# Weight loads placed two rounds later, and another group order in the last batch of a two-block attention kernel

**Trace summary.** One profiled execution on the slowest core, in us unless ns is written; L12 is line 12 of the kernel. 1 busy time (PEld: TensorE's weight loads), 2 busy tenths in 40 slices (PEclk: granted clock), 3 DMA queues, 4 the chain that ended last, 5 costly groups with the idle time before them and its releaser, 6 DMA issues.

```text
span 291.9 us, 6510 instructions; the slowest of 8 cores (288.0 to 291.9 us)
## 1 busy us (share of the span) xinstructions
PE 257.9 (88%) x2056; PEld 174.6 (60%) x2056; DVE 177.9 (61%) x489; ACT 165.1 (57%) x395; POOL 113.2 (39%) x294
## 2 busy tenths in 40 slices
PE   0684689999999999999999979899999999999863
PEld 0352444656656666666544557888876777776542
DVE  5656266666787767778677345343655876866221
ACT  8154247656567766666656554256546776684510
POOL 4551122144445545445444224500656665445000
PEclk9999599999999999999999999999999999999965
DMA  6319353345444333333322010001213322332000
GB/s 153 139 45 217 85 136 88 99 111 138 125 116 109 88 104 76 87 94 91 88 59 49 3 40 1 2 0 34 70 40 73 70 63 45 83 83 50 27 11 24
DMA packets 37201, 22.00 MB, mean 75 GB/s; under 512 B 7792, under 2 KB 35952, under 8 KB 37168
## 3 DMA queue, kind: packets, MB, share of 16 engines
q1 hardware_dynamic: 37168, 21.59, 30.4%
HBM read 6.00 MB, written 0.66 MB: 23 GB/s over the span
## 4 chain that ended last, share of the span: by engine, by line
PE 60%; DVE 4%; issue 3%; SPq 2%; ACT 2%; DMA 1%; POOL 0%; DVEq 0%; ACTq 0%; POOLq 0%
PE bank L730 6%; PE bank L703 4%; PE bank L719 4%; PE bank L1078 4%; PE bank L1675 3%; PE bank L692 3%; PE bank L1583 2%; PE bank L758 2%; PE bank L1725 2%; PE bank L1600 2%; PE bank L1063 2%; PE bank L1730 2%; PE bank L1622 2%; PE bank L1578 1%; PE bank L1064 1%
## 5 line engine op out<-in xcount | busy, mean ns | idle before, releaser
L569 DVE TENSOR_REDUCE negmax_a<-bank 128x4 f32<-128x512 f32 (+1 forms) x80 | 53.0, 670 | 29.5 <-PE bank L703 28.1
L499 ACT ACTIVATE pT_a<-bank 128x512 f32<-128x512 f32 (+1 forms) x80 | 47.8, 598 | 20.3 <-PE bank L719 19.7
L703 PE MATMUL bank<-kB_a,turned_a 128*128 128x512 f32 (+1 forms) x80 | 39.7, 501 | 6.2 <-DMA kB_a<-turned_a 5.7
L491 ACT ACTIVATE turned_a<-bank 128x512 fp32r<-128x512 f32 (+1 forms) x48 | 24.7, 528 | 36.0 <-PE bank L692 36.0
L730 PE MATMUL bank<-pT_a,vpad_a 128*32 128x128 f32 (+1 forms) x640 | 33.9, 285 | 0.0
L719 PE MATMUL bank<-qB_a,turned_a 128*128 128x512 f32 (+1 forms) x80 | 30.7, 416 | 0.3 <-DMA qB_a<-mT_a 0.3
L703 PEld LDWEIGHTS bank<-kB_a,turned_a 128*128 128x128 f32 x80 | 15.2, 191 | 18.4 <-issue 14.9
L1300 POOL TENSOR_TENSOR k1B_l<-k1d_l,last_pack_sb 96x1024 fp32r<-96x1024 f32 x8 | 15.2, 1894 | 27.6 <-ACT k1d_l L1354 27.6
L730 PEld LDWEIGHTS bank<-pT_a,vpad_a 128*32 128x32 f32 (+1 forms) x640 | 12.7, 108 | 20.7 <-issue 17.5
L122 POOL TENSOR_TENSOR veps<-MV,eps 128x1 f32<-128x1 f32 (+2 forms) x19 | 3.8, 199 | 49.0 <-DVE MV L603 44.2
L1470 DVE TENSOR_REDUCE negmax_l<-bank 128x4 f32<-128x464 f32 (+1 forms) x32 | 20.4, 657 | 3.8 <-PE bank L1618 3.7
(11 more groups left out here) (206 smaller groups left out, 635.5 us busy)
## 6 DMA issues: line engine op xcount, KB each, us to landing
kB_a<-turned_a SPq DMA_DIRECT2D x64, 80.0 KB, 2.2
qB_a<-turned_a SPq DMA_DIRECT2D x64, 80.0 KB, 2.2
qB_l<-qd_l SPq DMA_DIRECT2D x16, 128.0 KB, 2.5
kB_l<-kd_l SPq DMA_DIRECT2D x16, 116.0 KB, 2.4
ff_pack_sb<-in_ff_pack SPq DMA_DIRECT2D x4, 320.0 KB, 3.5
last_pack_sb<-in_last_pack SPq DMA_DIRECT2D x3, 240.0 KB, 2.9
VEC<-in_vectors SPq DMA_DIRECT2D x1, 640.0 KB, 8.0
out<-yt_l SPq DMA_DIRECT2D x8, 80.0 KB, 1.7
```

The costliest lines, as they stand in the source:

```text
L491: act.activation(blocks.turned[:, j % T_BUFS, a:b, :], bank[:, 0:128 * (b - a)].rearrange("p (g n) -> p g n", n=N), ACT.Copy).then_inc(tur ...
L499: act.activation(pT[0:keys(j), n % RING, :], T[n % 2][0:keys(j), :], ACT.Exp, scale=scale).then_inc(p_ready, 1)
L569: dve.tensor_reduce(negmax[:, j % 2, 4 * g:4 * g + 4], src, AX.X, ALU.max, negate=True).then_inc(s_reduced, 1)
L703: pe.matmul(S[n % 2][:, 0:4 * keys(j)], blocks.turned[:, j % T_BUFS, g, :], blocks.kB[:, j % 2, g, :, 0:keys(j)], start=True, stop=True).t ...
```

**Timings so far.**

| what | value |
|---|---|
| time, median of 3 runs | 296.51 us (295.45 to 296.76) |
| the profiled execution's own time | 294.1 us |
| its span, slowest of 8 cores | 291.9 us (288.0 to 291.9) |
| TensorE busy | 257.9 us, 88% of the span |
| VectorE, ScalarE, GpSimd busy | 177.9, 165.1, 113.2 us |
| TensorE busy from 60 to 180 us | 115.69 of 120 us |
| DMA engines' busy share, 12 to 20, 20 to 30, 42 to 60 us | 0.04, 0.93, 0.40 |

**Task.**

```python
x = _attn(h1, h1, q1, k1, v1, o1_w, o1_b, 20) + x
x = _attn(h2, context, q2, k2, v2, o2_w, o2_b, 20) + x
x = (a * gelu(g)) @ ff_w2 + ff_b2 + x            # a, g = split(h3 @ ff_w1 + ff_b1)
# second block, residual = x
hs = _mha(x @ Wq, enc @ Wk, enc @ Wv)             # main branch
ca_hs1 = _mha(ca_q1, residual, residual)          # small branch
ca_hs2 = _mha(ca_hs1 @ Wq, ca @ Wk_ca, ca @ Wv_ca)
out = (hs + ca_hs2) @ Wout + b_out + residual
```

**Change tried.** On SyncE the load of the context and of the cross attention's weights moves from round -2 to round 0, and the five chunks of the feed forward's weights move from rounds -1 to 3 (one each) to rounds 1 to 3 (two, two, one). In the second block's last item, TensorE runs groups 2 and 3 before groups 0 and 1. For that item the small branch's sums and transposes use bank `S[1]` in place of `PV1`, and the output projection uses `S[0]` in place of `TURN`. SyncE issues `maxima1` before `maxima` for that item, and ScalarE and VectorE get drains with orders of their own.

```diff
             def weights_at(i):
-                if i == -2:
+                if i == 0:
                     start.sync_cross(sp)
-                elif -1 <= i < 4:
-                    M.ff_w.load(sp, d, i + 1)
+                elif 1 <= i < 4:
+                    for chunk in range(2 * i - 2, min(2 * i, 5)):
+                        M.ff_w.load(sp, d, chunk)
...
+    def branch1(j):
+        return S[1] if j == LAST else PV1
...
+    def OUT(j):
+        return (S[0] if j == LAST else TURN)[:, 0:D]
+    GROUPS_IN_ORDER = (2, 3, 0, 1)
+    def place(j, n):
+        return 4 * j + (GROUPS_IN_ORDER.index(n) if j == LAST else n)
...
             at(key_blocks, i + 2)
+            if i + 1 == LAST:
+                maxima1(LAST)
             at(maxima, i + 1)
-            at(maxima1, i + 1)
+            if i + 1 != LAST:
+                at(maxima1, i + 1)
...
         def project_main(j):
             pe.wait_ge(hsT_ready, j + 1)
             pe.wait_ge(turned_copied, 3 * min(j + 5, B))
-            if j + 5 > B:
+            if j == LAST:
+                pe.wait_ge(s_reduced, 4 * B)
+            elif j + 5 > B:
                 pe.wait_ge(y_ready, j)
...
         # VectorE
+        def drain():
+            result(LAST - 3)
+            divide1(LAST - 1)
+            less_max2(LAST - 1)
+            result(LAST - 2)
+            divide2(LAST - 1)
+            divide1(LAST)
+            divide(LAST)
+            result(LAST - 1)
+            less_max2(LAST)
+            divide2(LAST)
+            result(LAST)
...
         # TensorE, the last item in drain()
-            scores_turned(i, 0)
-            turn_hs1(i - 1)
-            scores_turned(i, 1)
-            project_main(i - 2)
-            project_last(i - 2)
-            weighted(i, 0)
-            scores_turned(i, 2)
-            scores2(i - 1)
-            weighted(i, 1)
-            scores_turned(i, 3)
-            weighted(i, 2)
-            turn_num(i)
-            weighted(i, 3)
-            turn_p2(i - 1)
-            project_main(i - 1)
-            turn_num1(i)
-            turn_hs(i)
-            project_last(i - 1)
-            turn_hs1(i)
-            scores2(i)
-            project_main(i)
-            turn_p2(i)
-            project_last(i)
+            scores_turned(LAST, 2)
+            scores_turned(LAST, 3)
+            project_main(LAST - 2)
+            turn_hs1(LAST - 1)
+            weighted(LAST, 2)
+            project_last(LAST - 2)
+            scores_turned(LAST, 0)
+            weighted(LAST, 3)
+            scores2(LAST - 1)
+            scores_turned(LAST, 1)
+            weighted(LAST, 0)
+            project_main(LAST - 1)
+            turn_num1(LAST)
+            weighted(LAST, 1)
+            turn_p2(LAST - 1)
+            turn_hs1(LAST)
+            turn_num(LAST)
+            project_last(LAST - 1)
+            scores2(LAST)
+            turn_hs(LAST)
+            project_main(LAST)
+            turn_p2(LAST)
+            project_last(LAST)
```

More of the change, by code:

```diff
@@ L1150, in second_block, with num1, num1T_ps, hs1T_ps @@
     S, T, PV, PV1, TURN, PRJ = M.ps[0:2], M.ps[2:4], M.ps[4], M.ps[5], M.ps[6], M.ps[7]
+    LAST = B - 1
     num, numT_ps, hsT_ps = PV[:, 0:2 * N], PV[:, 256:512], PV[0:LA, 0:2 * N]
-    num1, num1T_ps, hs1T_ps, s2_ps = PV1[:, 0:2 * C], PV1[0:C, 192:448], PV1[0:LA, 0:2 * C], PV1[0:C, 448:480]
-    OUT = TURN[:, 0:D]
+    def branch1(j):
+        return S[1] if j == LAST else PV1
+    def num1(j):
+        return branch1(j)[:, 0:2 * C]
+    def num1T_ps(j):
+        return branch1(j)[0:C, 192:448]
+    def hs1T_ps(j):
+        return branch1(j)[0:LA, 0:2 * C]
+    def s2_ps(j):
+        return branch1(j)[0:C, 448:480]
+    def OUT(j):
[3 more added lines that the diff above has]
+        return 4 * j + (GROUPS_IN_ORDER.index(n) if j == LAST else n)
     QK, KV, xT_ps, maxT_ps = PRJ[:, 0:D + 32], PRJ[0:NE, 192:512], PRJ[0:LA, 0:2 * N], PRJ[0:4 * HL, 0:N]
@@ L1371, in high_halves, with scalar @@
            .then_inc(v_copied, 1)
-    def scalar(act, first_stage, last_stage):
+    def scalar(act, first_stage):
         def exps(j, n):
-            f = 4 * j + n
+            f = place(j, n)
             act.wait_ge(t_done, f + 1)
@@ L1384, in copy_num @@
         def copy_num(j):
-            act.wait_ge(pv_done, 4 * j + 2)
+            act.wait_ge(pv_done, place(j, 1) + 1)
             if j >= 1:
@@ L1390, in copy_num1 @@
         def copy_num1(j):
-            act.wait_ge(pv_done, 4 * j + 4)
+            act.wait_ge(pv_done, place(j, 3) + 1)
             if j >= 1:
                 act.wait_ge(num1_turned, j)
-            act.activation(num1S[:, :], num1, ACT.Copy).then_inc(num1_copied, 1)
+            act.activation(num1S[:, :], num1(j), ACT.Copy).then_inc(num1_copied, 1)
         def copy_hs1T(j):
@@ L1399, in copy_hs1T @@
                 act.wait_ge(s2_done, j)
-            act.activation(hs1T[:, :], hs1T_ps, ACT.Copy).then_inc(hs1T_ready, 1)
+            act.activation(hs1T[:, :], hs1T_ps(j), ACT.Copy).then_inc(hs1T_ready, 1)
         def copy_hsT(j):
@@ L1439, in high_halves_at @@
             high_halves(act, j)
-        stages(order, first_stage, last_stage)
+        def drain():
+            copy_hsT(LAST - 1)
+            copy_p2T(LAST - 2)
+            exps(LAST, 2)
+            exps(LAST, 3)
+            copy_hs1T(LAST - 1)
+            exps(LAST, 0)
+            exp2(LAST - 1)
+            copy_num1(LAST)
+            exps(LAST, 1)
+            copy_p2T(LAST - 1)
+            copy_num(LAST)
+            copy_hs1T(LAST)
+            exp2(LAST)
+            copy_hsT(LAST)
+            copy_p2T(LAST)
+        stages(order, first_stage, LAST)
+        drain()
     def copy_xT(dve, j):
@@ L1459, in low_halves, with vector @@
         dve.tensor_tensor(k1s[:, 64:CAK], QK[:, D:D + 32], k1s[:, 0:32].bitcast(F32), ALU.subtract).then_inc(low_ready, 1)
-    def vector(dve, first_stage, last_stage, between=None):
+    def vector(dve, first_stage, between):
         def reduce_max(j, n):
@@ L1490, in divide1 @@
             dve.wait_ge(num1_turned, j + 1)
-            by_head = num1T_ps.rearrange("p (h c) -> p h c", c=32)
+            by_head = num1T_ps(j).rearrange("p (h c) -> p h c", c=32)
             dve.reciprocal(rec1[:, :].unsqueeze(2), by_head[:, :, DL:DL + 1]).then_inc(rec1_ready, 1)
@@ L1502, in less_max2 @@
                 dve.wait_ge(e2_ready, j)
-            s2 = s2_ps.rearrange("p (n t) -> p n t", t=CA)
+            s2 = s2_ps(j).rearrange("p (n t) -> p n t", t=CA)
             dve.tensor_reduce(max2[:, :], s2, AX.X, ALU.max).then_inc(max2_ready, 1)
@@ L1526, in result @@
                 dve.wait_ge(stored[u], 16 * (j // 2))
-            dve.tensor_tensor(yt[:, u, :], OUT, M.X[:, j, :], ALU.add).then_inc(y_ready, 1)
+            dve.tensor_tensor(yt[:, u, :], OUT(j), M.X[:, j, :], ALU.add).then_inc(y_ready, 1)
         def copy_xT_at(j):
@@ L1667, in weighted @@
                 pe.wait_ge(xpad_copied, j + 1)
-                if j >= 1:
+                if j == LAST:
+                    pe.wait_ge(s_reduced, 4 * B)
+                elif j >= 1:
                     pe.wait_ge(max2_ready, 2 * j)
@@ L1673, in weighted @@
                 else:
-                    to, values, rows, cols = num1, xpad[:, j % 2, 4 * (n - 2) + r, :], N, C
+                    to, values, rows, cols = num1(j), xpad[:, j % 2, 4 * (n - 2) + r, :], N, C
                 last = pe.matmul(to[32 * r:32 * r + 32, cols * (n % 2):cols * (n % 2) + cols], values,
@@ L1687, in turn_num1 @@
             for t in range(2):
-                last = pe.transpose(num1T_ps[:, 128 * t:128 * t + 128], num1S[:, C * t:C * t + C], M.ident[:, :])
+                last = pe.transpose(num1T_ps(j)[:, 128 * t:128 * t + 128], num1S[:, C * t:C * t + C], M.ident[:, :])
             last.then_inc(num1_turned, 1)
@@ L1699, in turn_hs1 @@
             for t in range(2):
-                last = pe.transpose(hs1T_ps[:, C * t:C * t + C], hs1[:, LA * t:LA * t + LA], M.ident[0:C, 0:C])
+                last = pe.transpose(hs1T_ps(j)[:, C * t:C * t + C], hs1[:, LA * t:LA * t + LA], M.ident[0:C, 0:C])
             last.then_inc(hs1_turned, 1)
@@ L1707, in scores2 @@
             for t in range(2):
-                last = pe.matmul(s2_ps, hs1T[:, C * t:C * t + C], fold.wk2[:, j, 32 * t:32 * t + 32], start=(t == 0),
+                last = pe.matmul(s2_ps(j), hs1T[:, C * t:C * t + C], fold.wk2[:, j, 32 * t:32 * t + 32], start=(t == 0),
                                  stop=(t == 1))
@@ L1721, in project_main @@
             pe.wait_ge(turned_copied, 3 * min(j + 5, B))
-            if j + 5 > B:
+            if j == LAST:
+                pe.wait_ge(s_reduced, 4 * B)
+            elif j + 5 > B:
                 pe.wait_ge(y_ready, j)
             for t in range(2):
-                pe.matmul(OUT, hsT[:, j % 2, N * t:N * t + N], wout[:, t, :], start=(t == 0), stop=False)
+                pe.matmul(OUT(j), hsT[:, j % 2, N * t:N * t + N], wout[:, t, :], start=(t == 0), stop=False)
```

(34 more changed lines are left out.)

**Outcome.** Run time went down by 0.85%.

The change takes the kernel from 296.81 us to 294.56 us (medians of 20 runs each). The ratio is 0.9915 with a 95% interval of 0.9887 to 0.9942, so it is faster, by about 2.5 us by the ratio and 2.25 by the medians. 289.0 us was forecast, with a range up to 292.0.

What follows compares the result with a forecast made beforehand. TensorE was taken to bound the kernel between the two changed places, busy 115.69 of 120 us. About 5 us from the start plus 2.5 us from the end made 7.5 us: 296.51 to 289.0 us, range 286.0 to 292.0.

Steps and rivals of the forecast that it cites:

- the loads' term: Start: moving the context, cross weights and feed-forward loads later was to gain about 5 us.
- The sum is about 5 us: Start: TensorE's wait for the second item's keys shrinks about 4.8 us; up to 1 us lost, about as much regained.
- the next limit: Start: VectorE's last maximum of the first item holds the next turn of maxima to about 29 us, costing up to 1 us.
- I count no new wait: Rounds receiving the moved loads: DMA engines 0.40 busy, key copies over half a round ahead, so no added wait.
- should reach the end unchanged: Between start and end: TensorE is the bound, so the start's gain of about 5 us passes through whole.
- At a clock of 0.59: Last item's end: clock stays low for main-branch work before the second scores; the new order still gains 2.5 us.
- should come back: Start, 30 to 42 us: granted clock of 0.72 behind the pause recovers, giving about as much as the up to 1 us lost.
- The strongest way to the other side: Bunched loads delay third to fifth items' keys, some 3 us each round; the drain's orders stall: 298.5 us; slower 0.02.

**Why the prediction was wrong.**

Forecast were 7.5 us, 5 from the loads and 2.5 from the order of the end. Measured were about 2.5 us in all. The order alone brought about 2.0 us (ratio 0.9932) and the loads alone about 1.0 us (0.9966, interval up to 1.0005).

**The main cause of the shortfall is the loads' term: about 1 us or nothing in place of 5.** With the loads moved alone the kernel took 295.12 us against 296.26 us before on the same chip. Between the two kernels with the new order and a held clock, the moved loads made 0.9 us by the medians and nothing by the ratios.

**What kept the changed kernel from more is TensorE's clock in the last 20 us.** On most cores it halved within 2.7 us of the last item's maxima, and the slowest core sets the time. With ten matmuls without use in the waits of the end, and nothing else changed, the clock held on all eight cores to the last result and the kernel took 288.55 us instead of 294.56: 6.0 us less by the medians, and 4.4 us less by the ratios to before (0.9766 and 0.9915).

- *"The sum is about 5 us", for the moved loads: a wait of 4.8 us goes, up to 1 us is taken back at the next limit, and the clock gives about as much.* This step failed. The 4.8 us were read from the slowest core, where the wait was 5.22 us; the eight cores had 2.5 to 5.2 us, 3.9 in the mean. The wait went as forecast: at most 1.1 us were left, and the first item's maxima were copied at 29.5 to 30.4 us where about 29 had been read as the next limit. But two cores had copied them at 29.4 and 29.7 us before, so in the mean they came only 1.7 us earlier (31.7 to 29.9), and the second item's 2.4 us earlier (39.8 to 37.3).
- *"I count no new wait", for the moved loads.* This step failed too. The copies of keys kept their lead, as forecast. But the tiny copies of the second item's maxima were issued behind the same 840 KB and had no such lead: on four cores of the changed kernel TensorE waited 2.3 to 2.7 us for them, and 1.6 us on a fifth. The gain of one round was paid back in the next: the third item's maxima were copied at 48.4 us, in place of 48.5. With the loads moved alone less was paid back, and 1.9 us were left at the fifth item. With the cross weights issued behind those maxima this wait was gone on every core, and a wait of up to 2.4 us came back one item later.
- *The gain of the start "should reach the end unchanged".* With the loads moved alone it did not: of the 1.9 us, 1.0 was left where the last item's end begins. Part of the rest is a slow clock of 3.4 us on two cores near 171 us; the cause of the other part is open.
- *"At a clock of 0.59", which was expected "to stay low": 2.5 us for the end.* The size came near, 2.0 us with the new order alone, but the clock was not the one assumed, so part of the agreement is luck. The old order had been granted the full clock for some 10 us of the last item's end. With the new order the clock fell for good after 2.0 to 2.7 us on five of eight cores, and there the end took 20.3 to 20.6 us against 20.2 before: the order made up for the lost clock and no more. On the two cores that kept the clock for 13 us it took 15.2 and 15.6 us. The mean gain was 1.3 us (20.16 to 18.83). At equal clocks the order is worth more. With the clock held by filling in both, the old order's end took 17.7 us and the new one's 14.6, so 3.0 us. At the lower clock there is one core to compare, in the kernel with the loads moved alone: in the old order, with the clock low from 0.5 us on, its end took 23.8 us. Of the 3.2 us and more to the new order's 20.3 to 20.6 us, its earlier fall explains 1.1 us at most, by an estimate from half the clock over the 1.4 to 2.2 us between the falls.
- *The granted clock behind the start's pause "should come back".* It stayed at the full level from 30 to 42 us on five of eight cores, and fell there near 45 us, behind the new wait. On three the slow stretch near 30 us stayed, although the long wait was gone.
- *The strongest way to the other side*, that bunched loads hold up copies and the drain's orders stall, named the right place at the start with the wrong copy (keys in place of maxima), and took it for a loss where it only ate the gain.

That the filled change lands near the forecast 289.0 us does not bear the forecast out: its sum had 5 us from the loads, where about 1 us or less was measured, and nothing from a clock that is held, which gave 4.4 to 6.0.

On the clock, one line of the Trainium skill (TensorE: Matmul & The Clock Gate, Part 1) says that the monitor's window runs freely and does not begin anew with a kernel, so that the same kernel changes its clock at different points. The traces agree: in one execution, with the same instructions, the fall came between 2.0 and 13.2 us behind the same instruction on different cores. In the three unfilled kernels with the new order the clock fell early on 15 of 24 cores, 1.9 to 2.7 us behind that copy, and on none of them did it come back before the end. With the old order it fell early on 3 of 16 cores: on two before the change, 2.0 and 2.3 us behind the copy and back after 3.4 us, and on one with the loads moved alone, 0.5 us behind it and for good. Up to a fall at 1.9 us or later TensorE's instructions are the same in both orders. Why so many more cores lost the clock with the new order, and why it came back only with the old, was not settled.

**What to carry to other kernels.**

Read a wait from all cores before its removal is priced: here it was 5.2 us on the slowest core and 3.9 in the mean, and its removal made the next step 1.7 us earlier. Price a change in a thin stage at the clock that the stage may be granted after it, not at the one in the profile, and look at every core: when the slowest of eight counts, a gain on some cores is worth little until the clock is held on all. Matmuls without use in TensorE's waits are a cheap trial of that (ten of them gave 4.4 to 6.0 us here). When large loads move behind other work, look for every small copy that follows them in the same queue, not only for the large ones that waited before.

**What the hardware showed that I had not expected.**

- With the same program in one execution, two cores that began the last item's maxima 0.1 us apart (269.0 and 269.1 us, only the order of the end changed) needed 20.6 and 14.6 us for the rest, with 3.10 us of TensorE work in 268 to 272 us on both. The granted clock is what differs in these rows (0.87 and 1.00 there, 0.50 and 1.00 in the next 8 us).
- At the lower level the profile called TensorE busy for 4.00 of 4.00 us in two stretches in a row, and the clock stayed at 0.50 for 20.7 us to the end of the kernel (core 6 of the change, 273.5 to 294.2 us). Being busy in that sense did not bring it back.
- With the 5 us wait removed, a slow stretch of 3.4 us or more remained near 30 us on three cores of the change. On one of them, core 4, TensorE was busy for 1.79 of 4.00 us from 26 to 30 us without that wait.
